# Causal attention scores from two float32r parts in the halves of the PE's rows, with two-bank maximum items

## What was changed

Queries and keys are split into two float32r parts instead of three bf16 parts. The four products of parts take 32 rows, with the two rows of the maximum 34. Even heads of a group lie from partition 0 and odd ones from partition 64, and a maximum item is a pair of heads, one in each of two banks. The diagonal is masked by two bf16 matmuls for each head, over 64 rows each. The maximum is taken with its sign turned and is joined over the two halves of the keys before it is split. The parts, the maxima's rows and their transpose are f32 where they were bf16.

```diff
-PARTS = 3
+PARTS = 2
 KROWS = PARTS * PARTS * DH
 KALL = KROWS + 2
+HALF_P = P // 2
+PAIRS = HG // 2
 SCALE = DH ** -0.5
...
-    items = [(0, [0, 1, 2, 3], P), (1, [0, 1, 2, 3], 2 * P)]
-    items += [(qb, hs, HALF) for qb in (2, 3) for hs in ([0, 1], [2, 3])]
-    items += [(qb, [h], 2 * HALF) for qb in range(4, T) for h in range(HG)]
-    return items
+    pieces = [[(0, 0, 0), (CK, 1, 1)], [(1, 0, 0), (CK + 1, 1, 1)], [(2, 0, 0)], [(CK + 2, 1, 1)], [(3, 0, 0)],
+              [(CK + 3, 1, 1)]] + [[(qb, 0, 2)] for qb in range(CK, T)]
+    return [(hp, subs) for subs in pieces for hp in range(PAIRS)]
+def piece_width(qb, c):
+    return min((qb + 1) * P - c * HALF, HALF)
 
 
 def attention_steps():
...
-        stacks = [sb(f"stack{i}", [P, 2, HG, S], BF16) for i in range(4)]
-        qstk = [t[0:KALL, 0, :, :] for t in stacks]
-        kstk = [t[0:KALL, 1, :, :] for t in stacks]
+        stacks = [sb(f"stack{i}", [P, 2, PAIRS, S], F32R) for i in range(4)]
+        qstk = [[t[g * HALF_P:g * HALF_P + KALL, 0, :, :] for g in range(2)] for t in stacks]
+        kstk = [[t[g * HALF_P:g * HALF_P + KALL, 1, :, :] for g in range(2)] for t in stacks]
...
-        mx = [sb(f"mx{i}", [P, HG, T]) for i in range(2)]
-        mneg = [sb(f"mneg{i}", [P, P], BF16) for i in range(2)]
-        mrow = [sb(f"mrow{i}", [2 * HG * T, P], BF16) for i in range(2)]
+        mx = [sb(f"mx{i}", [P, HG, 3, CK]) for i in range(2)]
+        mneg = [sb(f"mneg{i}", [P, P]) for i in range(2)]
+        mrow = [sb(f"mrow{i}", [2 * HG * T, P]) for i in range(2)]
...
-        TILES_OF_STEP = [2, 2, 2, 2, 2, 2, 2, 0, 3, 2, 2, 1]
+        TILES_OF_STEP = [2, 2, 2, 1, 2, 2, 2, 0, 2, 2, 2, 1]
         plan = plan_items(TILES_OF_STEP, FIRST, TURN)
         assert sum(map(len, plan)) == NI
 
         AT_START = 2
-        TILES_OF_STEP_0 = [2, 3, 3, 3, 3, 3, 3, 0, 0, 0, 0, 0]
+        TILES_OF_STEP_0 = [2, 3, 3, 2, 3, 3, 2, 0, 0, 0, 0, 0]
...
             def keep_parts(b):
 
-                for n, (ready, tile) in enumerate(((s["q_split"], qsplit), (s["k_split"], ksplit))):
+                for n, (ready, tiles) in enumerate(((s["q_split"], (q_high[:], qr)), (s["k_split"], (k_high[:, 0:S], kr)))):
                     sp.wait_ge(ready, b + 1)
                     for a in range(PARTS):
                         sp.dma_start(parts_d[n, b * G:(b + 1) * G, :, a, :, :].rearrange("g h d s -> (g h) d s"),
-                                     tile[:, a, :]).then_inc(parts_written[n], 16)
+                                     tiles[a]).then_inc(parts_written[n], 16)
+            def load_ones():
+                for t in kstk:
+                    for g in range(2):
+                        sp.dma_start(t[g][KROWS:KALL, :, :].bitcast(F32).rearrange("n h s -> n (h s)"), ones_rows
+                                     ).then_inc(s["ones_loaded"], 16)
 
             def load_stacks(u, r):
 
-                def rows(n, at, part, count):
-                    src = parts_d[n, bass.ds(u, 1), :, part:part + count, :, :].rearrange("o h a d s -> (o a d) h s")
-                    sp.dma_start((qstk, kstk)[n][r][at * DH:(at + count) * DH, :, :], src).then_inc(stack_loaded[r], 16)
-                for turn in range(PARTS):
-                    rows(1, turn * PARTS, 0, PARTS)
-                    rows(0, turn * PARTS, turn, PARTS - turn)
-                    if turn:
-                        rows(0, turn * PARTS + PARTS - turn, 0, turn)
+                def rows(n, g, at, part, count):
+                    src = parts_d[n, bass.ds(u, 1), :, part:part + count, :, :].rearrange(
+                        "o (h g) a d s -> g (o a d) h s", g=2)[g]
+                    sp.dma_start((qstk, kstk)[n][r][g][at * DH:(at + count) * DH, :, :].bitcast(F32), src
+                                 ).then_inc(stack_loaded[r], 16)
+                for g in range(2):
+                    rows(1, g, 0, 0, 2)
+                    rows(0, g, 0, 0, 2)
+                    rows(0, g, 2, 0, 2)
+                    rows(1, g, 2, 1, 1)
+                    rows(1, g, 3, 0, 1)
+                    sp.dma_start(qstk[r][g][KROWS:KALL, :, :].bitcast(F32).rearrange("n h s -> n (h s)"), zero_rows_d
+                                 ).then_inc(stack_loaded[r], 16)
 
             def store_max_rows(u, par):
 
                 sp.wait_ge(s["scores_read"], (u + 1) * MI)
-                for n in range(2):
-                    sp.dma_start(qstk[par][KROWS + n:KROWS + n + 1, :, :].rearrange("o h (t q) -> o (h t) q", q=P),
-                                 mrow[par % 2][n * HG * T:(n + 1) * HG * T, :]).then_inc(mrow_stored[par % 2], 16)
+                for g in range(2):
+                    for n in range(2):
+                        row = KROWS + n
+                        sp.dma_start(qstk[par][g][row:row + 1, :, :].bitcast(F32).rearrange(
+                            "o h (t q) -> o (h t) q", q=P),
+                            mrow[par % 2][(2 * g + n) * PAIRS * T:(2 * g + n + 1) * PAIRS * T, :]
+                            ).then_inc(mrow_stored[par % 2], 16)
 
             def store_heads(u, c):
...
-                    pool.wait_ge(s[first], 2 * b + 1)
-                    pool.tensor_tensor(r, r, parts[:, 0, :], ALU.subtract).then_inc(s[rest], 1)
+                    pool.wait_ge(s[first], b + 1)
+                    pool.tensor_tensor(r.bitcast(F32R), r, high, ALU.subtract).then_inc(s[split_done], 1)
...
-                nc.scalar.copy(qsplit[:, 0, :], qr).then_inc(s["q_first"], 1)
-                act.wait_ge(s["q_rest"], b + 1)
-                nc.scalar.copy(qsplit[:, 1, :], qr).then_inc(s["q_first"], 1)
+                nc.scalar.copy(q_high[:].bitcast(F32R), qr).then_inc(s["q_first"], 1)
                 if past(b):
                     act.wait_ge(parts_written[1], 16 * PARTS * b)
                 act.wait_ge(s["roped"], 2 * b + 2)
-                nc.scalar.copy(ksplit[:, 0, :], kr).then_inc(s["k_first"], 1)
-                act.wait_ge(s["k_rest"], b + 1)
-                nc.scalar.copy(ksplit[:, 1, :], kr).then_inc(s["k_first"], 1)
+                nc.scalar.copy(k_high[:, 0:S].bitcast(F32R), kr).then_inc(s["k_first"], 1)
...
-            def third(b, first, rest, split, r, parts):
-                dve.wait_ge(s[first], 2 * b + 2)
-                dve.wait_ge(s[rest], b + 1)
-                v.tensor_tensor(parts[:, 2, :], r, parts[:, 1, :], ALU.subtract).then_inc(s[split], 1)
-            def third_q(b):
-                third(b, "q_first", "q_rest", "q_split", qr, qsplit)
...
             def read_item(u, r, n):
-                qb, hs, step = ITEMS[n]
-                w = (qb + 1) * P
-                at = ms[(r * MI + n) % 2]
+                hp, subs = ITEMS[n]
+                qb, c, a = subs[0]
+                w = piece_width(qb, c)
                 dve.wait_ge(s["scores_made"], u * MI + n + 1)
-                src = at[:, 0:w] if len(hs) == 1 else at[:, 0:len(hs) * step].rearrange(
-                    "p (h w) -> p h w", w=step)[:, :, 0:w]
-                v.reduce_max(mx[r % 2][:, hs[0]:hs[-1] + 1, qb], src, AX_X).then_inc(s["scores_read"], 1)
+                src = ms[(r * MI + n) % 2].rearrange("p (g k) -> p g k", g=2)[:, :, 0:len(subs) * w]
+                to = mx[r % 2][:, 2 * hp:2 * hp + 2, a:a + len(subs), qb % CK]
+                v.tensor_reduce(to, src.rearrange("p g (a k) -> p g a k", k=w), AX_X, ALU.max, negate=True
+                                ).then_inc(s["scores_read"], 1)
 
             def split_max(u, r):
 
                 dve.wait_ge(s["scores_read"], u * MI + NI)
-                m = mx[r % 2][:].rearrange("p h t -> p (h t)")
-                w = HG * T
-                neg = mneg[r % 2]
-                v.tensor_scalar(neg[:, 0:w], m, -1.0, None, ALU.mult).then_inc(s["mneg_ready"], 1)
+                m = mx[r % 2]
+                v.tensor_tensor(m[:, :, 1, :], m[:, :, 1, :], m[:, :, 2, :], ALU.min).then_inc(s["max_joined"], 1)
+                dve.wait_ge(s["max_joined"], u + 1)
+                least = m[:, :, 0:2, :].rearrange("p (h g) a t -> p g h (a t)", g=2)
+                neg = mneg[r % 2][:, 0:2 * HG * T].rearrange("p (g n h t) -> p n g h t", g=2, n=2, h=PAIRS)
+                for g in range(2):
+                    last = v.tensor_copy(neg[:, 0, g, :, :].bitcast(F32R), least[:, g, :, :])
+                last.then_inc(s["mneg_ready"], 1)
                 dve.wait_ge(s["mneg_ready"], 2 * u + 1)
-                v.scalar_tensor_tensor(neg[:, w:2 * w], m, -1.0, neg[:, 0:w], ALU.mult, ALU.subtract
-                                       ).then_inc(s["mneg_ready"], 1)
+                for g in range(2):
+                    last = v.tensor_tensor(neg[:, 1, g, :, :].bitcast(F32R), least[:, g, :, :], neg[:, 0, g, :, :],
+                                           ALU.subtract)
+                last.then_inc(s["mneg_ready"], 1)
 
             def copy_rows(u, r):
                 dve.wait_ge(s["scores_made"], u * MI + MI)
```

(152 more changed lines are left out.)

## What the kernel has to compute

```python
def _L0_attn_ref(x, Wq, Wk, Wv, Wo):
    B, S, _ = x.shape                       # 4, 1024, 128
    H, Dh = (N_HEADS, HEAD_DIM)             # 16, 8
    q = (x @ Wq.T).reshape(B, S, H, Dh)
    k = (x @ Wk.T).reshape(B, S, H, Dh)
    v = (x @ Wv.T).reshape(B, S, H, Dh)
    q, k = _rope(q, k)
    scores = jnp.einsum('bqhd,bkhd->bhqk', q, k) * scale
    causal = jnp.triu(jnp.ones((S, S), dtype=bool), k=1)
    scores = jnp.where(causal, -jnp.inf, scores)
    attn = jax.nn.softmax(scores, axis=-1)
    out = jnp.einsum('bhqk,bkhd->bqhd', attn, v).reshape(B, S, H * Dh)
    return out @ Wo.T

xn = _layernorm(x, axis=-1)
x = x + _L0_attn_ref(xn, ...) + _L0_ffn_ref(xn, ...)   # top 2 of 8 experts, C = 128, F = 512
```

## Where the time went without the edit

| | before |
|---|---|
| median of the timed runs | 874.41 us |
| profiled execution | 870.95 us |
| its span | 869.2 us |
| PE busy | 748.2 us (86%) |
| PE's weight loads | 394.8 us (45%) |
| DVE (VectorE) busy | 599.3 us (69%) |
| ACT (ScalarE) busy | 457.3 us (53%) |
| POOL (GpSimd) busy | 267.0 us (31%) |
| PE's share of the chain that ended last | 77% |
| mean granted clock of TensorE | 0.884 |

### Its profile

How to read it: one execution, slowest core, us unless ns; L and a number is a source line. 1 busy time by engine, 2 the same in 40 slices (tenths; PEclk the granted TensorE clock), 3 DMA queues, 4 the chain that set the end, 5 groups by cost and what they waited for, 6 DMA issues and landing times.

```text
span 869.2 us, 18087 instructions
## 1 busy us (share of the span) xinstructions
PE 748.2 (86%) x5142; PEld 394.8 (45%) x5142; DVE 599.3 (69%) x969; ACT 457.3 (53%) x1093; POOL 267.0 (31%) x309
## 2 busy tenths in 40 slices
PE   0877286597959899999989999999999989898987
PEld 0555232232313244444434444599999942333233
DVE  7666897465636677787767878666666645887434
ACT  0332302345635567776756777666666634555632
POOL 7344501527463531112112111100000043656732
PEclk9978755888877799999989999999999975979879
DMA  7125788108250415331231233022222241111543
GB/s 186 49 97 119 158 203 200 37 11 234 84 101 17 92 35 145 63 63 24 42 63 30 35 63 62 8 68 66 69 68 68 70 86 28 46 32 41 141 125 101
DMA packets 65679, 70.22 MB, mean 81 GB/s; under 512 B 9820, under 2 KB 46780, under 8 KB 65496
## 3 DMA queue, kind: packets, MB, share of 16 engines
q1 hardware_dynamic: 61528, 61.08, 29.1%
q0 software_dynamic: 4096, 8.40, 3.3%
HBM read 42.52 MB, written 24.56 MB: 77 GB/s over the span
## 4 chain that ended last, share of the span: by engine, by line
PE 77%; DVE 10%; issue 5%; ACT 4%; another core or an unknown queue 2%; POOL 1%; DMA 1%; DVEq 0%; ACTq 0%; POOLq 0%
PE bank L1120 19%; PE bank L1105 18%; PE bank L1088 15%; PE bank L1162 8%; PE bank L1180 8%; PE bank L1090 4%; DVE mx L843 3%; ACT probs L663 3%; DVE tiles_s L737 2%; PE bank L1045 1%; PE bank L1055 1%; PE bank L1050 1%; PE bank L1171 1%; PE bank L1203 1%
## 5 line engine op out<-in xcount | busy, mean ns | idle before, releaser
L663 ACT ACTIVATE probs<-bank 128x512 f32<-128x512 f32 (+3 forms) x768 | 332.6, 494 | 277.0 <-PE bank L1105 225.8
L843 DVE TENSOR_REDUCE mx<-bank 128x1 f32<-128x640 f32 (+6 forms) x352 | 348.9, 1026 | 129.3 <-PE bank L1090 95.6
L1105 PE MATMUL bank<-stack 74*128 74x512 bf16 (+3 forms) x768 | 234.4, 353 | 49.1 <-issue 22.7
L574 POOL TENSOR_SCALAR_AFFINE_SELECT probs<-probs 128x512 f32<-128x512 f32 x128 | 81.8, 641 | 478.2 <-ACT probs L663 477.0
L1088 PE MATMUL bank<-stack 72*128 72x512 bf16 (+3 forms) x768 | 215.4, 360 | 9.1 <-DVE mx L843 7.7
L1120 PE MATMUL bank<-probs,vst 128*32 128x512 f32 (+3 forms) x1536 | 181.5, 547 | 1.4 <-POOL probs L574 1.3
L1105 PEld LDWEIGHTS bank<-stack 74*128 74x128 bf16 x768 | 63.3, 100 | 228.7 <-ACT probs L663 116.0
L1090 PE MATMUL bank<-mask_b,ident_b 128*128 128x128 bf16 x512 | 112.6, 233 | 0.0
L1088 PEld LDWEIGHTS bank<-stack 72*128 72x128 bf16 x768 | 75.3, 104 | 68.5 <-DVE mx L843 21.6
L1162 PE MATMUL bank<-tiles_s,staged 128*128 128x128 f32 x576 | 78.7, 280 | 0.8 <-ACT tiles_s L668 0.8
L1180 PE MATMUL bank<-staged,qsplit 128*128 128x128 f32 x576 | 76.9, 277 | 0.5 <-DVE ksplit L936 0.5
(11 more groups left out here) (119 smaller groups left out, 455.5 us busy)
## 6 DMA issues: line engine op xcount, KB each, us to landing
stack<-parts_d SPq DMA_DIRECT2D x64, 192.0 KB
slots_in_d<-probs SPq DMA_DIRECT2D x1, 4608.0 KB, 22.2
tiles_s<-slots_in_d SPq DMA_DIRECT2D x72, 64.0 KB, 1.8
slots_out_d<-ksplit SPq DMA_DIRECT2D x72, 64.0 KB, 1.5
early<-in_w_experts SPq DMA_DIRECT2D x1, 4112.0 KB
stack<-parts_d SPq DMA_DIRECT2D x32, 128.0 KB
parts_d<-qsplit SPq DMA_DIRECT2D x12, 256.0 KB, 3.3
parts_d<-ksplit SPq DMA_DIRECT2D x12, 256.0 KB, 3.1
```

What stands on the lines that cost most here:

```text
L574: pool.affine_select(out=t, in_=t, compare_op=ALU.is_ge, fill=0.0, base=0, pattern=[[0, HG], [1, P]], channel_multiplier=-1).then_inc(s["d ...
L663: nc.scalar.activation(probs[n % 3][:, h, q0:HALF], st_of(at)[:, 0:HALF - q0], ACT.Exp, scale=SCALE).then_inc(s["probs_made"], 1)
L843: v.reduce_max(mx[r % 2][:, hs[0]:hs[-1] + 1, qb], src, AX_X).then_inc(s["scores_read"], 1)
L1105: mm(st_of(at)[:, 0:HALF - q0], kstk[r][:, h, kb * P:(kb + 1) * P], qstk[r][:, h, c * HALF + q0:(c + 1) * HALF], start=True, stop=True).th ...
```

## Forecast, written ahead of the run

The prediction took PE to bound the attention units, with VectorE setting the pace after the change. From 874 us it took 50 for the first twelve units and 8 for the last four: 816, rounded to 818 us, range 775 to 872.

## Timing with the edit

Run time went up by 24.4%.

The changed kernel takes 1087.79 us against 874.77 us, medians of 10 runs each: a ratio of 1.2436 (95% interval 1.2392 to 1.248). The profiled execution of after has a span of 1085.8 us, before 869.2 us.

What follows compares the result with a forecast made beforehand.

Steps and rivals of the forecast that it cites:

- The sum: Whole kernel: 874 less 50 us in the first twelve units and 8 in the last four, 816, rounded to 818 us.
- The step that failed: Attention units: PE no longer sets the pace; VectorE does, with 23.5 to 24 us a unit, 26 with uneven steps.
- some 17 us a unit plus gaps: PE in an attention unit: scores fall from 15.4 to about 7.7 us, masks to about 1.3, products stay at 7.7.
- a milder form: Attention: pairs don't overlap or the clock falls as PE idles, ending near 870 us; no own chance, slower overall 0.12.
- float32r streams like bf16: Score matmuls in attention: if a float32r column costs a bf16 one and pairs overlap, 15.4 us falls to about 7.7.
- The strongest way to the other side: Score pairs: float32r streams like f32, 36 pairs at 0.85 us, unit about 40, total about 1,020; slower overall 0.12.
- 26 us a unit: Regular attention units: expected time with steps of uneven width, 4.5 us saved a unit, about 50 in the first twelve.
- 7.7 us a unit by columns: Products of probabilities and values on PE in an attention unit: 7.7 us, left the same by the change.
- every pair as overlapped: Score matmuls in attention: two heads in separate row halves and banks run together, scores falling from 15.4 to about 7.7 us.
- VectorE's maxima: Attention units: 21.0 us a unit; 20 instead of 22 items save a few tenths, the longer split adds about 0.6.
- The front: Ahead of attention: loses the third parts on VectorE but stores more, so about even.
- the experts: Expert stretch, 152 us from 521: stays as it was.

## Afterwards

### Why the prediction was wrong

The forecast was 818 us (775 to 872) and the kernel took 1087.79. Attention runs in 16 units of one sequence and four heads; a full step of a unit makes four transposed score matmuls of 512 columns, which feed the exponentials, then the products of probabilities and values, with the score matmuls for the maxima (items of two heads) in between.

**The main cause is TensorE's clock.** The changed score matmuls cover 34 rows of a half each where those before covered 72 or 74, and with them the granted clock stays at 0.50, which is 1.2 GHz, through the first twelve units, and but for its last 55 us through the rest of attention. The untouched products of a full step went from 0.99 to 1.86 us and a regular unit from 29.0 to 46.3 us; attention grew by 214 of the 217 us of the span. Two edits, one to each kernel, show that it is the rows. The kernel before, with its score matmuls cut to 34 rows and otherwise the same, had a clock of 0.50 in attention and took 1262.16 us. The changed kernel, with zero rows added until each half was covered by 64, took 874.58 us at a mean clock of 0.886, with the same scores. Pairs are not the reason: with both heads in one half the clock stayed at 0.50 and the kernel took 1284.18 us. Nor is float32r by itself: with float32r over all 128 rows the clock was 1.00 in regular units.

**The sum took its durations at full clock.** The step that failed was the sentence that PE, relieved of half of its score columns, no longer sets the pace, so that VectorE bounds a unit at 24 to 26 us. PE was given some 17 us a unit plus gaps; it was busy for 46.1 (138.22 us in three units). Its prices (0.22 us for 512 columns, 0.99 us for the products) were those of a clock near 1.00, and the change took that clock away. The prediction did name a falling clock, but as a milder form that would end near 870 us and with PE's idle time as its reason. PE was busy for 138.22 of 139 us at 0.50, so idle time was not the reason. The Trainium skill, "TensorE: Matmul & The Clock Gate", section "What's actually happening", says that the gate is set "based on how busy the PE has been recently"; by the profile's busy time this trace does not agree, and the measurement decides.

**That float32r streams like bf16 was right.** At 1.2 GHz both heads of a 512-column item together took 0.43 us on the chain. With both heads in one half, at the same clock, the two took 0.85. The strongest way to the other side, that float32r streams as slowly as the f32 products (0.99 us for a step's 512 columns before, against 0.22 for 512 bf16 columns; about 1,020 us), was not what happened; that it came nearer to the time is chance. The Trainium skill, "TensorEngine Tiling (Array Packing)", section "Theoretical Speedup", gives up to 2x where the rows are at most 64. The items' pair agrees (0.43 against 0.85 us); the four transposed scores of a step do not reach it (1.77 us in pairs against 2.00 one after the other).

**Even at full clock the gain forecast was not there.** The forecast was 26 us a unit. The padded kernel has 29 at a clock of 1.00, as the kernel before has, and PE is busy for 27.7 of them (55.49 us in two units), where the forecast had some 17 plus gaps. By its prices a full step would be 1.87 us of PE (0.99 for the products and four pairs at 0.22); in the padded kernel it took 2.83. The products were put at 7.7 us a unit by columns, where nine full steps' worth at 0.99 are 8.9. The prediction counted every pair as overlapped, where on the chain of that step only the first two of the four transposed heads are: the fourth waits for the first head's exponential (0.59 us) since only three banks rotate, and then runs alone (0.49 us). It also left out the weight loads, whose mean at a clock of 1.00 is 184 ns in the padded kernel and 97 before; the first pair after the products takes 0.47 us, not 0.22. That this wait and the loads together make up the difference is argued from the chain and was not tried. The milder form of the prediction had pairs that do not overlap end near 870 us. With each head over all 128 rows and no pairs at all, float32r took 949.48 us and 35.5 us a unit: pairing is worth about 6 us a unit, and the way from bf16 in 72 or 74 rows to float32r in 128 costs about as much.

**What held.** VectorE's maxima hardly changed, as forecast: 348.9 us in all before, 354.6 after and 344.7 in the padded kernel. Before, that is 21.8 us in each of 16 units, where the forecast read 21.0 from one stretch. VectorE as a whole was busy for 24.7 us a unit after and 23.7 in the padded kernel, where 23.5 to 24 was forecast; the size was about right, but VectorE did not set the pace. The front, forecast about even, grew by 1.5 us, and the experts, forecast to stay, by 1.2.

**What stays open.** Why bf16 pairs over the same 34 rows had the clock at 0.78 in one stretch, and took 913.59 us, while float32r pairs stayed at 0.50. In bf16 the weight loads are shorter (100 ns against 295), but no run separates that from the type. The run in bf16 was timed once.

### What to carry to other kernels

A rewrite that puts fewer rows through TensorE can cost it half of its clock, as 34 rows for 72 did here, so price a PE-bound plan at both levels, and read the granted clock of the stretch before any other row of the profile after. Where the clock falls with PE busy all the time, try to widen the operands with zero rows: here that added no columns, cost about 7 us once for the filling, and brought 213 us back in all. In a plan to run two heads side by side, count the free banks at the moment the pair is issued against the engine that empties them; here the chain of a full step has only one of two transposed pairs side by side.

### What the runs showed of the hardware that was not expected

- Zero rows keep the clock up as data does: the changed kernel and the padded one differ in zero rows alone, with mean clocks of 0.612 and 0.886.
- One 128-row bf16 matmul of 512 columns added to the changed kernel ahead of each of the 320 items did not hold the clock. This kernel took from 1176.3 us (mean clock 0.669) to 1262.2 us (0.605); in the profiled run three units ran at 1.00, and later ones at 0.50.
- At a clock of 1.00 a float32r weight load of 128 columns took 184 ns on average over 64 rows and 187 over 128, against 97 ns in bf16 over 74 rows.
